# Attention context in an early-fusion block: both images' patch keys weighted by one product of 64 output rows

### What is the reference?

```python
# x: (32, 192, 128), already normalised; 64 patch tokens, then 128 text tokens
H = 8
hd = 16
Q, K, V = (proj(W_q), proj(W_k), proj(W_v))          # (B, H, T, 16)
scores = jnp.einsum('bhtd,bhsd->bhts', Q, K) / 4
attn = jax.nn.softmax(scores, axis=-1)
ctx = jnp.einsum('bhts,bhsd->bhtd', attn, V)
ctx = ctx.transpose(0, 2, 1, 3).reshape(B, T, D)
out = jnp.einsum('btd,ed->bte', ctx, W_o)
y = out + x
```

### What does the change do?

The column order becomes text then patches for each image (tile k = 1 of every transpose writes its two halves to two places). `value` computes the patch values as two products of 64 output rows. `vxs` keeps, for patch keys, both images' values of one head side by side, and `weigh` multiplies the patch keys of a head once, with 64 output rows (image 0's 32, image 1's 32) and 192 columns. The text keys are still multiplied by image and head, 32 output rows each. The context now has, on its partitions, two heads of both images, and on its columns the 192 tokens of one pair of heads; `turn_context` turns it with matmuls against a re-ordered identity, 4 for the text and 8 for the patches, in place of 6 transposes. A `columns` helper is new.

```diff
--- before.py
+++ after.py
@@ -159,6 +159,13 @@
 
 
 
+        def columns(a, k):
+            if k == 1:
+                return a.rearrange("p (b c) -> p b c", b=2)[:, :, TXT:SEQ]
+            return a[:, k // 2 * SEQ:k // 2 * SEQ + TXT]
         stack_d = dram("stack_d", [2, 6, P, COLS], F16)
         sorted_d = dram("sorted_d", [(NE + 1) * CAP, ROW])
         expert_d = dram("expert_d", [2 * TOKENS, D])
@@ -215,7 +222,9 @@
         kst = [stk[:, i, 0, :, :] for i in range(4)]
         qst = [stk[:, i, 1, :, :] for i in range(4)]
         vxs = sb("vxs", [P, 4, 4, HEADS, 2 * HD])
-        vx = [vxs[:, i, :, :, :] for i in range(4)]
+        vtext = [vxs[:, i, 0:2, :, :] for i in range(4)]
+        vpat = [vxs[:, i, 2:4, :, :].rearrange("p a h r -> p (a h r)").rearrange("p (h b r) -> p h b r", h=HEADS, b=2) for i in range(4)]
         mx = ring("mx", 2, [P, TILES, 2, 4])
         mxT = ring("mxT", 2, [HEADS, COLS], F16)
         pexs = [sb(f"pexs{i}", [P, MERGED, 2, COLS]) for i in range(2)]
@@ -565,9 +574,9 @@
                 act.wait_ge(pe_v, p + 1)
                 after(act, pe_av, p - 4, 2)
                 v = gen_of("v", p)[:, 0:COLS].rearrange("p (t h r) -> p t h r", t=TILES, r=HD)
-                act.activation(vx[p % 4][:, 1:3, :, 0:HD], v[:, 0:TILES:2, :, :], ACT.Copy)
-                act.activation(vx[p % 4][0:PAT, 0, :, 0:HD], v[0:PAT, 1, :, :], ACT.Copy)
-                act.activation(vx[p % 4][PAT:P, 3, :, 0:HD], v[PAT:P, 1, :, :], ACT.Copy).then_inc(a_vx, 1)
+                act.activation(vtext[p % 4][:, :, :, 0:HD], v[:, 0:TILES:2, :, :], ACT.Copy)
+                act.activation(vpat[p % 4][0:PAT, :, 0, 0:HD], v[0:PAT, 1, :, :], ACT.Copy)
+                act.activation(vpat[p % 4][PAT:P, :, 1, 0:HD], v[PAT:P, 1, :, :], ACT.Copy).then_inc(a_vx, 1)
 
             def mxt(p):
                 act.wait_ge(pe_mxtr, p + 1)
@@ -718,7 +727,7 @@
                 pe.wait_ge(a_xn, p + 1)
                 freed(gen_at, "xtr", p)
                 for k in range(TILES):
-                    last = pe.transpose(gen_of("xtr", p)[:, k * P:(k + 1) * P], xn[p % 10][:, k, :], ident[:, :])
+                    last = pe.transpose(columns(gen_of("xtr", p)[:, 0:COLS], k), xn[p % 10][:, k, :], ident[:, :])
                 last.then_inc(pe_xtr, 1)
 
             def key_query(p):
@@ -738,8 +747,11 @@
             def value(p):
                 pe.wait_ge(a_xT, p + 1)
                 freed(gen_at, "v", p)
-                for k in range(TILES):
-                    last = pe.matmul(gen_of("v", p)[:, k * P:(k + 1) * P], xT[p % 2][:, k * P:(k + 1) * P], wqkv[:, 2, :],
+                x, v = xT[p % 2], gen_of("v", p)
+                for b in range(2):
+                    pe.matmul(v[:, 2 * b * P:(2 * b + 1) * P], x[:, b * SEQ:b * SEQ + TXT], wqkv[:, 2, :], start=True, stop=True)
+                for b in range(2):
+                    last = pe.matmul(v[PAT * b:PAT * (b + 1), P:2 * P], x[:, b * SEQ + TXT:(b + 1) * SEQ], wqkv[:, 2, :],
                                      start=True, stop=True)
                 last.then_inc(pe_v, 1)
 
@@ -754,10 +766,10 @@
                             rows = slice(64 * half, 64 * half + STACK - 1)
                             keys = k[rows, j, b * SEQ:(b + 1) * SEQ]
                             if len(js) == 1:
-                                dst, queries = mbk[:, half, b * SEQ:(b + 1) * SEQ], q[rows, j, 2 * b * P:(2 * b + 1) * P]
+                                dst, queries = mbk[:, half, b * SEQ:(b + 1) * SEQ], q[rows, j, b * SEQ:b * SEQ + TXT]
                             else:
                                 dst = mbk[PAT * b:PAT * (b + 1), half, i * SEQ:(i + 1) * SEQ]
-                                queries = q[rows, j, P + b * PAT:P + (b + 1) * PAT]
+                                queries = q[rows, j, b * SEQ + TXT:(b + 1) * SEQ]
                             last = pe.matmul(dst, queries, keys, start=True, stop=True)
                 last.then_inc(pe_m, 1)
 
@@ -765,7 +777,7 @@
                 pe.wait_ge(d_mx, p * MERGED + MERGED)
                 freed(gen_at, "mxtr", p)
                 for k in range(TILES):
-                    last = pe.transpose(gen_of("mxtr", p)[0:HEADS, k * P:(k + 1) * P],
+                    last = pe.transpose(columns(gen_of("mxtr", p)[0:HEADS, 0:COLS], k),
                                         mx[p % 2][:, k, :, :].rearrange("p a b -> p (a b)"), ident[:, :])
                 last.then_inc(pe_mxtr, 1)
 
@@ -781,10 +793,10 @@
                             rows = slice(64 * half, 64 * half + STACK)
                             queries = q[rows, j, b * SEQ:(b + 1) * SEQ]
                             if len(js) == 1:
-                                dst, keys = sbk[:, half, b * SEQ:(b + 1) * SEQ], k[rows, j, 2 * b * P:(2 * b + 1) * P]
+                                dst, keys = sbk[:, half, b * SEQ:(b + 1) * SEQ], k[rows, j, b * SEQ:b * SEQ + TXT]
                             else:
                                 dst = sbk[PAT * b:PAT * (b + 1), half, i * SEQ:(i + 1) * SEQ]
-                                keys = k[rows, j, P + b * PAT:P + (b + 1) * PAT]
+                                keys = k[rows, j, b * SEQ + TXT:(b + 1) * SEQ]
                             last = pe.matmul(dst, keys, queries, start=True, stop=True)
                 last.then_inc(pe_s, 1)
 
@@ -792,34 +804,45 @@
                 pe.wait_ge(a_vx, p + 1)
                 pe.wait_ge(a_pex, p * MERGED + 3 * g + 3)
                 freed(av_at, f"av{g}", p)
-                v, e = vx[p % 4], pex[p % 2]
-                for b in range(2):
-                    for part in range(2):
-                        for i in range(4):
-                            head = 4 * g + i
-                            pair, half = i // 2, i % 2
-                            dst = avb[32 * i:32 * i + 32, b * SEQ:(b + 1) * SEQ]
-                            if part == 0:
-                                pe.matmul(dst, v[:, 1 + b, head, :], e[3 * g + 2 * pair][:, half, b * SEQ:(b + 1) * SEQ],
-                                          start=True, stop=False)
-                            else:
-                                last = pe.matmul(dst, v[:, 3 * b, head, :], e[3 * g + 1][:, half, pair * SEQ:(pair + 1) * SEQ],
-                                                 start=False, stop=True)
+                e = pex[p % 2]
+                for pair in range(2):
+                    dst = avb[:, pair * SEQ:(pair + 1) * SEQ]
+                    for half in range(2):
+                        for b in range(2):
+                            at = 64 * half + 32 * b
+                            pe.matmul(dst[at:at + 32, :], vtext[p % 4][:, b, 4 * g + 2 * pair + half, :],
+                                      e[3 * g + 2 * pair][:, half, b * SEQ:(b + 1) * SEQ], start=True, stop=False)
+                    for half in range(2):
+                        last = pe.matmul(dst[64 * half:64 * half + 64, :],
+                                         vpat[p % 4][:, 4 * g + 2 * pair + half, :, :].rearrange("p b r -> p (b r)"),
+                                         e[3 * g + 1][:, half, pair * SEQ:(pair + 1) * SEQ], start=False, stop=True)
                 last.then_inc(pe_av, 1)
 
             def turn_context(p):
                 pe.wait_ge(a_cx, p * 2 + 2)
                 freed(wide_at, "ctr", p)
-                for k in range(TILES):
-                    for g in range(2):
-                        last = pe.transpose(wide[:, (2 * k + g) * P:(2 * k + g + 1) * P], cx[g][p % 2][:, k * P:(k + 1) * P], ident[:, :])
+                text = wide[:, 0:4 * P].rearrange("t (b h r) -> t h b r", b=2, r=2 * HD)
+                patches = wide[:, 4 * P:6 * P].rearrange("t (h r) -> t h r", r=2 * HD)
+                pick = ident[:, :].rearrange("p (h b r) -> p h b r", h=2, b=2)
+                for g in range(2):
+                    for pair in range(2):
+                        h, at = 4 * g + 2 * pair, pair * SEQ
+                        last = pe.matmul(text[:, h:h + 2, :, :], cx[g][p % 2][:, at:at + TXT], pick, start=True, stop=True)
+                for g in range(2):
+                    for pair in range(2):
+                        h, at = 4 * g + 2 * pair, pair * SEQ + TXT
+                        for b in range(2):
+                            last = pe.matmul(patches[PAT * b:PAT * (b + 1), h:h + 2, :], cx[g][p % 2][:, at:at + PAT], pick[:, :, b, :],
+                                             start=True, stop=True)
                 last.then_inc(pe_ctr, 1)
 
             def turn_c(p):
                 pe.wait_ge(d_cn, p + 1)
                 freed(gen_at, "cntr", p)
                 for k in range(TILES):
-                    last = pe.transpose(gen_of("cntr", p)[:, k * P:(k + 1) * P], cn[p % 2][:, k, :], ident[:, :])
+                    last = pe.transpose(gen_of("cntr", p)[:, k * P:(k + 1) * P], cn[p % 2][:, (0, 2, 1)[k], :], ident[:, :])
                 last.then_inc(pe_cntr, 1)
 
             def project(p):
```

(10 more changed lines are left out.)

### What does the profiler show before the change?

The page is one execution under the profiler, slowest core; times in us unless marked ns, Lnnn a source line. Parts: engine busy times, 40 slices in busy tenths (PEclk is TensorE's granted clock), DMA queues, the critical chain, the costliest instruction groups (busy, mean ns, idle before and its releaser), DMA issues.

```text
span 632.5 us, 15180 instructions
## 1 busy us (share of the span) xinstructions
PE 492.8 (78%) x4392; PEld 377.4 (60%) x4392; DVE 448.3 (71%) x1760; ACT 338.2 (53%) x791; POOL 311.3 (49%) x446
## 2 busy tenths in 40 slices
PE   4688788877857978888868689788899999997500
PEld 3465455554524645555535479678799999997400
DVE  5867576866655578766736757586698888887667
ACT  4466456654536557556545444543555555554454
POOL 2530222376633365764663777656556555565400
PEclk9999687897877799886867879899899999998955
DMA  5175845425255222132310484576798888778298
GB/s 155 43 192 148 203 94 125 112 78 135 68 160 128 63 75 74 39 103 88 107 38 5 136 249 146 167 206 211 213 313 274 266 269 260 262 256 260 96 357 241
DMA packets 77732, 101.47 MB, mean 160 GB/s; under 512 B 14335, under 2 KB 61730, under 8 KB 77651
## 3 DMA queue, kind: packets, MB, share of 16 engines
q1 hardware_dynamic: 70082, 87.05, 46.5%
q0 software_dynamic: 6416, 12.93, 5.8%
q10 hardware_dynamic: 1152, 0.52, 0.4%
HBM read 74.31 MB, written 32.28 MB: 169 GB/s over the span
## 4 chain that ended last, share of the span: by engine, by line
PE 39%; DVE 11%; issue 7%; another core or an unknown queue 6%; DMA 5%; SPq 5%; ACT 4%; POOL 3%; POOLq 0%; DVEq 0%; ACTq 0%
PE sbk L883 12%; PE mbk L895 5%; PE avb L895 5%; SPq L403 2%; PE sbk L788 2%; PE avb L803 2%; PE avb L806 2%; PE mbk L761 2%; DMA stk<-stack_d 2%; PE mbk L873 1%; DMA stack_d<-kq 1%; DVE mx L1075 1%; POOL sorted_d L1555 1%; PE mbk L815 1%
## 5 line engine op out<-in xcount | busy, mean ns | idle before, releaser
L1569 POOL DMA_INDIRECT expert_d<-pexs,dest x103 | 107.0, 1039 | 85.8 <-DVE pexs L1361 60.7
L1075 DVE TENSOR_REDUCE mx<-mbk 128x4 f32<-128x768 f32 x96 | 91.2, 950 | 66.1 <-PE mbk L761 47.7
L1555 POOL DMA_INDIRECT sorted_d<-pay,slot x96 | 96.1, 1001 | 45.0 <-issue 25.9
L580 ACT ACTIVATE pexs<-sbk 128x768 f32<-128x768 f32 x96 | 77.5, 808 | 46.3 <-PE sbk L788 35.8
L883 PE MATMUL sbk<-pexs,stk 128*128 128x256 f32 (+1 forms) x304 | 73.0, 385 | 4.8 <-ACT pexs L621 4.7
L621 ACT ACTIVATE pexs<-sbk,stk 128x256 f32<-128x256 f32 (+1 forms) x152 | 58.5, 458 | 22.9 <-PE sbk L883 17.3
L761 PE MATMUL mbk<-stk 48*64 48x192 f16 (+1 forms) x512 | 38.1, 280 | 35.5 <-DVE mx L1075 23.2
L883 PEld LDWEIGHTS sbk<-pexs,stk 128*128 128x128 f32 x304 | 55.7, 203 | 12.7 <-ACT pexs L621 4.4
L788 PE MATMUL sbk<-stk 49*64 49x192 f16 (+1 forms) x512 | 37.4, 276 | 17.4 <-ACT pexs L580 10.5
L761 PEld LDWEIGHTS mbk<-stk 48*64 48x64 f16 (+1 forms) x512 | 14.1, 105 | 60.0 <-issue 47.1
L615 ACT ACTIVATE pexs<-mbk 128x256 f32<-128x256 f32 (+1 forms) x56 | 20.6, 367 | 54.4 <-PE mbk L873 30.5
(11 more groups left out here) (237 smaller groups left out, 1145.1 us busy)
## 6 DMA issues: line engine op xcount, KB each, us to landing
stk<-pack_d SPq DMA_DIRECT2D x38, 706.5 KB
pexs<-pack_d SPq DMA_DIRECT2D x18, 706.5 KB
stk<-stack_d SPq DMA_DIRECT2D x64, 144.0 KB, 3.2
xn<-sorted_d SPq DMA_DIRECT2D x47, 132.0 KB
stack_d<-kq SPq DMA_DIRECT2D x16, 384.0 KB
pack_d<-in_w SPq DMA_DIRECT2D x16, 256.0 KB
stack_d<-kq SPq DMA_DIRECT2D x16, 192.0 KB
stk<-expert_d SPq DMA_DIRECT2D x6, 384.0 KB, 6.5
```

Source lines behind the costliest of these rows:

```text
L580: act.activation(pex[p % 2][m][:, :, :], sbk[:, :, 0:COLS], ACT.Exp, scale=0.25).then_inc(a_pex, 1)
L1075: dve.tensor_reduce(dst, mbk[:, :, 0:COLS].rearrange("p h (c s) -> p h c s", c=2), AX.X, ALU.max).then_inc(d_mx, 1)
L1555: pool.indirect_dma_start(sorted_d[:, :], bass.IndirectOffsetOnAxis(ap=slot[p % 6][:, 2 * k + w:2 * k + w + 1], axis=0), pay[p % 6][:, k, ...
L1569: pool.indirect_dma_start(expert_d[:, :], bass.IndirectOffsetOnAxis(ap=dest[fin % 6][:, k:k + 1], axis=0), ye[fin % 4][:, k, :], None, bou ...
```

### How long did it take before?

| what | before |
|---|---|
| median of 3 runs | 633.74 us |
| the profiled execution | 634.51 us, span 632.5 us |
| mean granted TensorE clock | 0.873 of full |
| PE busy (TensorE matmul) | 492.8 us, 78%, 4392 instructions |
| PEld busy (TensorE weight load) | 377.4 us, 60% |
| DVE busy (VectorE) | 448.3 us, 71% |
| ACT busy (ScalarE) | 338.2 us, 53% |
| POOL busy (GpSimd) | 311.3 us, 49% |
| chain that ended last | PE 39%, DVE 11%, issue 7%, DMA 5%, ACT 4% |
| attention products, 67 to 365 us | PE busy 235 of 298 us |
| experts, 365 to 594 us | PE busy 212 of 229 us |

### What happened to the run time?

Run time went up by 4.4%.

The changed kernel takes 663.73 us (median of 10 runs, 660.32 to 667.03) against 636.28 us for the kernel before (10 runs, 632.07 to 644.09): a ratio of 1.0442, 95% interval 1.0402 to 1.0482. It is slower by some 27 us. The profiled execution took 658.45 us, a little less than any of the ten, with a span of 656.6 us.

A forecast was written before the change was run, and what follows sets the result against it. No engine was taken as full in attention; TensorE, with its fixed order, was the largest part of the chain of waits. Weighting added nothing; turning's 24 us became about 11 us of time, giving 645 us, range 635 to 657 us.

The forecast's parts named there:

- the weighting put at nothing: Weighting of values in attention: four waves per group of four heads before and after, each streaming 192 columns, so no gain.
- the share of 45%: Transposes in attention: 6.6 of their 14.4 us lay in the chain, so 24 us extra become about 11 us of time.
- The change acts in the attention stage: Attention, 67 to 365 us: no engine full, TensorE the largest part of the chain of waits; experts behind unchanged.
- Two 64-row products run side by side: Weighting in attention: two 64-row products share a wave; patch keys need half as many matmuls, still streaming 192 columns.
- Turning takes 1.5 us more a pair: Context turning in attention: text 1.1 us plus patches 1.25 us, 2.35 for 0.84 us; some 24 us over 16 pairs.
- The way out: Attention: patch products at 0.04 us, extra in TensorE's waits, 256 fewer matmuls; about 631 us; faster by over 0.5%: chance 0.08.

The follow-up runs named there:

- that edit alone: Changed kernel with the text part of the context turned by four transposes in place of four float32 products, patches still by eight 64-row products: 648.9 us.

### Why was the prediction wrong?

The main cause of the slower time is the context's turning. Six transposes became four float32 products against the identity plus eight small ones, 0.90 us a pair became 2.20 us, 21 us over 16 pairs, and with six transposes put back, which leaves out the sorting by image and head, the changed kernel took 643.3 us in place of 663.7. The second cause is the weighting of the values: its waves (the products that run side by side) alternate between tiles of 32 and of 64 output rows, a call takes 1.88 us in place of 1.44, and with 32-row products put back the kernel took 653.6 us. With both put back it took 638.5 us, against 636.3 us for the kernel before; beside it on the same chip the kernel before was 1.2% faster, with an interval that holds 0.

The prediction was slower, to 645 us with a range of 635 to 657; the measured 663.7 us lies outside. It failed by two terms, the weighting put at nothing and the share of 45%. Point by point:

- *The change acts in the attention stage and the experts keep their work.* Right: 23.2 of the 24.1 us of extra span are there when the experts' first products start.
- *Two 64-row products run side by side, and a call of the weighting is again four waves.* Right as far as it went: a wave of two 64-row products takes 0.47 us, where one of four 32-row products beside it takes 0.46, and two patch waves in a row, without text products between, took 0.80 us, where two single ones take 0.95.
- *The weighting gains nothing and loses nothing.* Here a step failed: a wave was priced by its streams alone. At each change between 32 and 64 output rows the weights of the next wave were not loaded behind the running one (a pause of 0.3 us in the weight loads, where there was none), and the next wave started 0.46 us later in place of 0.33. With three such borders inside a call that is 0.44 us at the higher clock, and 13 us of TensorE over 32 calls. Regrouping the same products so that only two borders were left brought the call to 1.73 us. The Trainium skill, "TensorEngine Tiling (Array Packing)", section "Key Properties", says that changing the tiling mode, not just the tile, drains TensorE; the trace agrees, with 0.13 to 0.15 us a border. With 32-row products put back TensorE spent 17.6 us less on the weighting and the kernel took 10 us less; with the turning already back it was 20.4 us less for 5 us. So the loss was 5 to 10 us of time.
- *Turning takes 1.5 us more a pair, 24 us in all.* Near: 1.3 us and 21 us. Two errors met. The sixteen patch passes were put at 0.08 us each and took 0.04, so a turning at the higher clock took 1.74 us and not 2.35; but the sum took every pair at the higher clock, and in stretches at the lower one it came to as much as 3.04 us. The text passes, 0.14 us each, were right.
- *Of the extra, 45% reaches the time.* This term was mis-sized the most. The share was the transposes' part in one chain of waits, 6.6 of 14.4 us. Measured: taking the turning's 21 us away gave 15 to 20 us, 70 to 100%; and in the stage 28 us of extra TensorE work made 22 us, about 80%. What looked like slack was not free: the engines behind TensorE waited for what it did later. Plainest is VectorE, which divides the turned context. Its waits for the last turning product in the stage, before and after (us in total, times, longest):

```profile
DVE rden L1080 <- PE mbk L815: 7.1, 7, 2.1
DVE rden L1103 <- PE mbk L837: 30.0, 15, 4.0
```

  That is 22.9 us more, of the 26.5 us by which VectorE's idle time in the stage grew, and with six transposes put back the wait was 7.6 us. TensorE in its turn had been idle for 61.9 of 298 us, 31 us of it for maxima on VectorE (20.7 us) and exponentials on ScalarE (10.1 us), and both wait for the products that stand behind the turning in TensorE's fixed order. ScalarE's wait for scores before its exponentials also grew, from 33.9 to 42.6 us, but it does not follow the kernel's time: with 32-row products, 10 us faster, it was 52.1 us. That delayed work lengthens this ring is the reading that fits; it was not tested by itself.
- *The way out was that fewer matmuls shorten the waits for issue and the rest hides in gaps.* It didn't come about: with 256 matmuls fewer the weighting cost TensorE 13 us more.

In sum, 11 us were forecast and 27 measured. The missing 16 are the weighting, 5 to 10 us by the runs, and the turning's greater share of the time.

What stays open: how the two causes divide where they overlap. Alone, they give back 10 and 20 us, together 25. These figures are rough: the changed kernel was not run on the chip of these three variants, and its runs elsewhere spread from 655.4 to 667.0 us. One part of the overlap is seen: with the turning alone put back the weighting, unaltered, took 85.4 us of TensorE in place of 77.9, at a mean clock of 0.81 for 0.83 in the stage. Why far less of the weighting's TensorE time than of the turning's reached the kernel's time is open too, and so is whether the new column order, the value product in two pieces and the strided copies cost a few us.

### What carries over to other kernels?

Count passes and changes of tile size on TensorE, not instructions: halving the products of a wave saved nothing as the streams kept their length, and alternating 32- and 64-row tiles cost 0.13 to 0.15 us at each change, so group products by tile size or keep one size. Where a transpose can write through a reordered output view, don't replace it by a float32 product with a permuted identity, which makes two passes for one: that edit alone gave back 15 us here. And a share taken from one chain of waits is a poor measure of what a change on an engine with a fixed order will cost: of the turning's extra 70 to 100% came through and not 45%, of what 32-row products saved in the weighting some 25 to 60%. Look at who waits for the result of the work that grows.

### What did the runs show of the hardware that was not expected?

Between waves of 32-row float32 products with 192 columns the weights of the next wave are loaded behind the running one, and waves start 0.33 us apart; between a 32-row and a 64-row wave they aren't, and it is 0.46 to 0.48 us, at the higher clock. Two 64-row waves in a row took 0.80 us together. And float32 passes of 64 output rows and 64 columns took 0.04 us each (sixteen in 0.62 us), where passes with 128 columns of weights took 0.14 us even when only 8 columns were streamed: six in 0.83 us in the kernel before, as long as six with 128 streamed columns.
